# The bias of the attention scores: written into the score banks by ScalarE instead of added by TensorE products

## What was changed

For all but the first two score steps, the two bias matmuls of a step are gone. ScalarE instead writes the bias of the batch, repeated over two banks and four heads, into `sc[q]` ahead of the products (`fill_scores`), and all three score matmuls accumulate on it. A fill waits until the previous content of `sc[q]` was copied out; the products wait for the fill. ScalarE's order in `body` is also changed: both `normalise2` now stand behind both `xnT_upper`, with `ctx_upper(0)` between them. In `tail` only the fills are added. The set-up makes one batch's bias rows instead of two.

```diff
+                def fill_scores(t, q):
+                    if not has(I, 0) or (is_fixed(I) and g == 0 and t == 0):
+                        return
+                    act.wait_ge(scores_ready, g * 4 + (2 * t + q - 1))
+                    stand_alone(act)
+                    keys_of = bias[:, batch, :].unsqueeze(1).unsqueeze(1)
+                    act.activation(sc[q][:, :, 0:QK].rearrange("p m (h k) -> p m h k", h=QH),
+                                   keys_of.to_broadcast([P, 2, QH, KEYS]), ACT.Copy).then_inc(sc_filled, 1)
...
             def body(I, batch, batch1):
+                fill_scores(0, 0)
+                fill_scores(0, 1)
                 pt_upper(0)
                 scores_out(0, 0)
                 pt_upper(1)
+                fill_scores(1, 0)
                 scores_out(0, 1)
                 pt_upper(2)
+                fill_scores(1, 1)
                 scores_out(1, 0)
-                normalise2(0)
                 pt_upper(3)
                 scores_out(1, 1)
                 xnT_upper(0)
+                xnT_upper(1)
+                normalise2(0)
+                ctx_upper(0)
                 normalise2(1)
-                xnT_upper(1)
-                ctx_upper(0)
                 exponentials(0)
                 pt_upper(4)
...
                 def scores(t, q):
-                    if is_fixed(I):
-                        wait(pe, scores_ready, g * 4 + 2 * t + q - 1)
-                    else:
-                        pe.wait_ge(scores_ready, g * 4 + (2 * t + q - 1))
+                    first = is_fixed(I) and g == 0 and t == 0
+                    if not first:
+                        pe.wait_ge(sc_filled, g * 4 + (2 * t + q - 1))
                     for mm in range(2):
                         m = 2 * q + mm
-                        pe.matmul(sc[q][:, mm, 0:QK], ones_r[:, :], bias_parts[:, batch, :],
-                                  start=True, stop=False, skip_group_check=True)
+                        if first:
+                            pe.matmul(sc[q][:, mm, 0:QK], ones_r[:, :], bias_parts, start=True, stop=False,
+                                      skip_group_check=True)
                         last = three(sc[q][:, mm, 0:QK], qT, KB, lambda z: z[:, m, t * P:(t + 1) * P],
                                      lambda z: z[:, batch, m, :], False, True)
```

More of the change, by code:

```diff
@@ L215, in flamingo_block @@
         tgbo = A("tgbo", [P, D])
-        bias_parts = A("bias_parts", [P, BATCH, QK], F32R)
+        bias = A("bias", [P, BATCH, KEYS])
         keys = A("keys", [P, 2, BATCH])
@@ L273, in flamingo_block @@
         gw_rows = row[0][0:NE, 1, 0:D]
-        bias = row[1][:, 1, 64:64 + BATCH * KEYS].rearrange("p (b k) -> p b k", b=BATCH)
+        bias_parts = ctxT[0][:, :, :].rearrange("p c k -> p (c k)")[:, 0:QK]
         ktmp = [s_flat[0][:, DC * D + 2 * P:DC * D + 2 * P + BATCH * KEYS],
@@ L329, in flamingo_block @@
         scores_ready = sem("scores_ready")
+        sc_filled = sem("sc_filled")
         max_ready = sem("max_ready")
@@ L931, in gate_exponentials @@
                         act.activation(ex[:, :, :], lm[:, :, :], ACT.Exp).then_inc(gate_exp, 1)
-                return pt_upper, scores_out, exponentials, xnT_upper, h2T_copy, ctx_upper, q_upper, normalise2, normalise_x, gate_exponentials
+                return (pt_upper, scores_out, exponentials, xnT_upper, h2T_copy, ctx_upper, q_upper, normalise2, normalise_x,
+                        gate_exponentials, fill_scores)
             def body(I, batch, batch1):
-                pt_upper, scores_out, exponentials, xnT_upper, h2T_copy, ctx_upper, q_upper, normalise2, normalise_x, gate_exponentials = stages(I, batch, batch1)
+                (pt_upper, scores_out, exponentials, xnT_upper, h2T_copy, ctx_upper, q_upper, normalise2, normalise_x,
+                 gate_exponentials, fill_scores) = stages(I, batch, batch1)
+                fill_scores(0, 0)
+                fill_scores(0, 1)
                 pt_upper(0)
@@ L962, in tail @@
             def tail(last, after, end):
-                pt_upper, scores_out, exponentials, _, h2T_copy, ctx_upper, _, normalise2, _, gate_exponentials = last
+                pt_upper, scores_out, exponentials, _, h2T_copy, ctx_upper, _, normalise2, _, gate_exponentials, fill_scores = last
+                fill_scores(0, 0)
+                fill_scores(0, 1)
                 pt_upper(0)
@@ L983, in tail @@
                 split1(0, 16)
-                pt_upper, _, _, _, h2T_copy, ctx_upper, _, normalise2, _, gate_exponentials = after
+                pt_upper, _, _, _, h2T_copy, ctx_upper, _, normalise2, _, gate_exponentials, _ = after
                 for j in range(6):
@@ L993, in tail @@
                 h2T_copy(1)
-                _, _, _, _, h2T_copy_end, _, _, normalise2, _, gate_exponentials_end = end
+                _, _, _, _, h2T_copy_end, _, _, normalise2, _, gate_exponentials_end, _ = end
                 normalise2(0)
@@ L1134, in _ @@
             small(dve.memset(bias[:, :, :], PADDED))
-            small(dve.memset(bias_parts[:, :, :].bitcast(F32), 0.0))
+            small(dve.memset(bias_parts.bitcast(F32), 0.0))
             def row_stats(g, st, mv, ve, stats, var, scaled):
@@ L1175, in sides @@
                 dve.wait_ge(consts_made, 2)
[L1176 to L1179, removed]
+                low, both = ktmp[0][0:2, 0:KEYS], bias_parts[0:2, 0:KEYS]
+                small(dve.tensor_copy(both, bias[0:2, 0, :]))
+                small(dve.tensor_tensor(low, bias[0:2, 0, :], both.bitcast(F32), ALU.subtract))
                 small(dve.tensor_scalar(both, both.bitcast(F32), ident[0:2, 0:1], None, ALU.mult))
@@ L1182, in sides @@
                 for hh in range(1, QH):
-                    small(dve.tensor_copy(bias_parts[0:2, :, hh * KEYS:(hh + 1) * KEYS], both.bitcast(F32)))
+                    small(dve.tensor_copy(bias_parts[0:2, hh * KEYS:(hh + 1) * KEYS], both.bitcast(F32)))
                 dve.wait_ge(gates_made, 1)
```

## What the kernel has to compute

```python
q = (tgt @ Wq_w.T + Wq_b).reshape(b, sq, NUM_HEADS, HEAD_DIM)
scores = jnp.einsum('bthd,bshd->bhts', q, k * scale)
scores = scores + attn_bias[:, None, None, :]
pad = jnp.where(memory_key_padding_mask, 0.0, -jnp.inf)
scores = scores + pad[:, None, None, :]
attn = jax.nn.softmax(scores, axis=-1)
ctx = jnp.einsum('bhts,bshd->bthd', attn, v)
out = ctx.reshape(b, sq, EMBED_DIM) @ out_w.T + out_b
...
x = x + jnp.tanh(g_xattn[0]) * out     # then layer norm, gate, top-1 experts
```

## Where the time went without the edit

| | before |
|---|---|
| time, median of 3 executions | 1168.0 us (1163.98 to 1168.11) |
| profiled execution: its own time, and its span | 1166.52 us, span 1164.8 us |
| PE busy | 1091.6 us (94%) |
| DVE busy | 696.7 us (60%) |
| ACT busy | 517.7 us (44%) |
| POOL busy | 314.7 us (27%) |
| share of PE in the chain that ended last | 88% |
| granted TensorE clock, mean | 0.975 |
| stretch 100 to 411 us (bodies in steady state): PE, DVE, ACT, POOL busy | 308.16, 242.95, 184.13, 194.45 us |

### Profiler output for the unedited kernel

How to read it: one execution, slowest core, us unless ns; L and a number is a source line. 1 busy time by engine, 2 the same in 40 slices (tenths; PEclk the granted TensorE clock), 3 DMA queues, 4 the chain that set the end, 5 groups by cost and what they waited for, 6 DMA issues and landing times.

```text
span 1164.8 us, 20387 instructions
## 1 busy us (share of the span) xinstructions
PE 1091.6 (94%) x6864; PEld 993.8 (85%) x6864; DVE 696.7 (60%) x1220; ACT 517.7 (44%) x794; POOL 314.7 (27%) x397
## 2 busy tenths in 40 slices
PE   5879999999999999858999899999999999999996
PEld 4678999999999999646888899988989999998985
DVE  5657787778777777724437653356733453336763
ACT  2445665565555665523424633324523322323551
POOL 3045666666666666540001000001000010001000
PEclk9989999999999999967999999999999999999998
DMA  8921222111122211124243552227462225224640
GB/s 309 380 81 55 73 75 73 73 72 74 73 68 85 76 63 48 48 95 169 75 144 124 203 194 75 74 76 244 159 207 73 73 78 164 74 74 147 226 155 17
DMA packets 66594, 135.25 MB, mean 116 GB/s; under 512 B 4166, under 2 KB 4434, under 8 KB 66446
## 3 DMA queue, kind: packets, MB, share of 16 engines
q1 hardware_dynamic: 60677, 120.03, 30.1%
q0 software_dynamic: 4720, 12.83, 2.9%
q10 hardware_dynamic: 1048, 0.45, 0.1%
HBM read 101.51 MB, written 34.49 MB: 117 GB/s over the span
## 4 chain that ended last, share of the span: by engine, by line
PE 88%; DVE 3%; issue 3%; DMA 2%; ACT 2%; POOL 1%; ACTq 0%; SPq 0%; POOLq 0%; DVEq 0%
PE sc L1625 13%; PE sc L1627 12%; PE sc L1626 12%; PE acc L1625 12%; PE acc L1627 12%; PE acc L1626 12%; PE tp L1647 4%; PE sc L1667 2%; PE tp L1682 1%; DMA raw_w<-in_L_xattn_Wkv_w_dram 1%; PE tp L1627 1%; PE tp L1626 1%; PE tp L1625 1%; PE tp L1720 1%; PE tp L1859 1%
## 5 line engine op out<-in xcount | busy, mean ns | idle before, releaser
L1033 ACT ACTIVATE hid<-sc,b1T 128x320 f32<-128x320 f32 (+2 forms) x169 | 88.0, 523 | 313.4 <-PE sc L1627 240.0
L792 POOL DMA_INDIRECT out_dram<-xr x27 | 27.1, 1003 | 610.5 <-DVE xr L1538 605.0
L1479 DVE CAST hidT1h<-hid 128x256 fp32r<-128x256 f32 (+2 forms) x64 | 24.7, 385 | 140.2 <-ACT hid L1033 137.1
L657 POOL TENSOR_TENSOR s<-s,mx 128x1232 f32<-128x1232 f32 x32 | 72.4, 2263 | 41.0 <-DVE mx L1260 40.9
L666 POOL TENSOR_TENSOR s<-s,rden 128x1232 f32<-128x1232 f32 x32 | 72.0, 2252 | 28.6 <-DVE rden L1309 28.6
L1625 PE MATMUL acc<-xnTl,WqTh 128*128 128x256 f32 x256 | 74.9, 293 | 3.3 <-DVE xnTl L1317 3.3
L1627 PE MATMUL acc<-xnTh,WqTh 128*128 128x256 f32 x256 | 72.5, 283 | 0.0
L1626 PE MATMUL acc<-xnTh,WqTl 128*128 128x256 f32 x256 | 72.4, 283 | 0.0
L1479 DVE CAST hidT0h<-hid 128x256 fp32r<-128x256 f32 (+2 forms) x64 | 24.8, 387 | 78.6 <-ACT hid L1033 78.6
L1647 PE MATMUL tp<-ident,s 128*128 128x128 f32 x384 | 59.0, 278 | 8.8 <-POOL s L666 5.9
L864 ACT ACTIVATE PT0h<-tp 128x512 fp32r<-128x512 f32 x48 | 28.5, 595 | 85.2 <-PE tp L1647 85.2
(11 more groups left out here) (292 smaller groups left out, 3656.3 us busy)
## 6 DMA issues: line engine op xcount, KB each, us to landing
raw_w<-in_L_ffn_w_dram SPq DMA_DIRECT2D x64, 1024.0 KB, 6.7
dispatched_rows<-row SPq DMA_DIRECT2D x1, 10320.0 KB, 40.5
xr<-dispatched_rows SPq DMA_DIRECT2D x7, 1290.0 KB, 8.2
x_in<-in_x_dram SPq DMA_DIRECT2D x16, 512.0 KB, 4.9
row<-in_x_dram SPq DMA_DIRECT2D x16, 512.0 KB, 3.8
out_dram<-row SPq DMA_DIRECT2D x16, 512.0 KB, 2.8
raw_w<-in_L_xattn_Wkv_w_dram SPq DMA_DIRECT2D x2, 1024.0 KB, 13.3
b2b<-in_L_ffn_b_dram SPq DMA_DIRECT2D x8, 256.0 KB, 3.9
```

The costliest lines, as they stand in the source:

```text
L657: pool.tensor_tensor(st, st, mx[p][:, t, :].unsqueeze(2).to_broadcast([P, HEADS, KEYS]), ALU.subtract).then_inc(s_shifted, 1)
L792: pool.indirect_dma_start(out_flat, bass.IndirectOffsetOnAxis(ap=xr[odd][:, b, C_TOK:C_TOK + 1].bitcast(I32), axis=0), xr[odd][:, b, 0:D], ...
L1033: act.activation(dst, up_out(j, k, h, alone), ACT.Relu, bias=b1T[:, bass.ds(col + j, 1)]).then_inc(hid_made, 2 // parts_of(k))
L1479: dve.tensor_copy(hi, hid_of(j, k)).then_inc(hid_hi, 1)
```

## Forecast, written ahead of the run

TensorE was taken to bound the first phase (busy 308 of 311 us); 10 to 12 us lost in 13 bodies, less 1.5 to 2 us given back, made about +9 us: 1177 us, range 1166 to 1184 us.

## Timing with the edit

Change in run time: +2.6%.

The changed kernel takes 1196.36 us (1195.19 to 1197.83), the one before 1168.05 us. The ratio is 1.0258, with a 95% interval of 1.0238 to 1.0278: about 28 us slower, where 9 us were forecast.

A forecast was written before the change was run, and what follows sets the result against it.

The forecast's parts named there:

- The late second norm: Bodies holding both stages: h2_t(0) starts 1.2 us later behind normalise2(1), net 0.75 to 0.9 us lost in each of 13.
- the last fill of a body: Score steps of a body: the last fill may cost about 0.1 us of what the shorter last two steps give.
- The removed products: Score steps: two matmuls fewer save 0.28 us a step, 1.1 us a body, about 17 us if all counted.
- the half saved ahead of `probs_t(2)`: First two score steps of a body: their saved 0.56 us turn into a longer wait for VectorE's lower half.
- the other half: Last two score steps of a body: their saved 0.56 us arrive, less about 0.1 us for the last fill.
- the sum, "about +9 us": Whole kernel: 10 to 12 us lost in 13 bodies, 1.5 to 2 us given back elsewhere, about +9 us.
- the bodies without a second norm and the tail: Two bodies without the second norm, and the tail: they give back 1.5 to 2 us.
- The other side: VectorE's chain moves up, h2_t(0) waits less, most of 17 us arrive: about 1155 us; faster by over 0.5% given 0.1.

## Review

### Why the prediction was right in its sign and wrong in its size

The forecast was 1177 us, slower by about 9, with 1184 us as the upper bound; measured were 1196.36 us.

**Main cause.** ScalarE's new order puts `normalise2(1)` (half of the second layer norm) behind `ctx_upper(0)`, which makes `h2_t(0)` on TensorE (the transposes of that norm's output) late, and in half of the longer bodies of the first phase the clock then falls to half for about 3.4 us. With that reordering alone and the bias products kept the kernel took 1197.63 us (1.0282 times the kernel before); with the fills alone (the writes of the bias by ScalarE) and the old order it took 1174.25 us (1.0066). The two do not add up, because behind the late norm the shorter scores do count: twelve bodies grew by 30.2 us with the reordering alone and by 21.3 us with both.

**The late second norm.** The forecast said that `h2_t(0)` would lose 0.75 to 0.9 us a body, net of what the shorter scores give. Right, at its upper end: bodies at the full clock went from 27.31 to 28.22 us, 0.91 us more. With the reordering alone the loss was 1.27 us, where 1.2 us had been worked out. One size in it was too small: the last fill of a body was put at about 0.1 us and holds the products of the fourth score step for 0.23 us.

**The removed products.** It said that the half saved ahead of `probs_t(2)`, the third transposes of a body, would turn into a longer wait for VectorE. Right: that wait grew from 0.22 to 0.78 us, and these transposes start 3.57 us behind the first ones of the body, against 3.56 before. In the old order the other half isn't earned either: with the fills alone twelve bodies took 327.02 us against 327.66.

**The step that failed: the sum, "about +9 us", priced the change by the waits in a body alone.** It put TensorE's clock and the experts' phase at nothing, without a reason. Both lie outside the dependencies that the forecast followed.

- *The clock, about 10 us.* In half of the bodies after, TensorE's granted clock falls from 2.4 to 1.2 GHz for about 3.4 us right behind the 16 gate products of eight columns, and such a body takes 29.94 us and not 28.22: 6 x 1.72 us in twelve bodies. It isn't the new wait that does it: with that wait filled by other matmuls the same bodies had the same falls. It goes with the longer body: the kernel before with nothing but about 1 us of extra matmuls in each body had falls in six of twelve too. And it needs the narrow products: with each of them 64 columns wide the changed kernel had no fall in these bodies and took 1187.31 us, 9.05 us less. Bodies of 27.3 us mostly escaped: none of twelve fell before, none with the fills alone, one with the fills alone and 92 idle matmuls put behind the phase. Why is open; that the gate products of these bodies mostly come at a harmless moment fits, but no run moved them without making the body longer. The Trainium skill, "TensorE: Matmul & The Clock Gate", Part 1, says that the low clock is the default, released by activity, and that the monitor runs free of the kernel. The traces agree in so far as the same gate products are followed by a fall in some bodies and not in others; that the free-running monitor is the reason is not shown. The trace of before held a hint that a short lull of TensorE can cost the clock: 0.4 us into the last projection but one, for which TensorE had waited 1.94 us, the clock fell to half for 3.41 us (475.60 to 479.01 us).
- *The place of the code, about 8 us.* The change takes 92 matmuls out of TensorE's program ahead of the code of the second phase, the experts'. That phase went from 612.69 to 620.74 us with the same work, with waits of up to 2.8 us on TensorE that no operand explains. With the fills, the old order and 92 idle matmuls put back between the phases it took 612.64 us, against 621.82 us without them. Not every shift costs: with 99 more matmuls in the program of the kernel before it took 613.9 us. The Trainium skill, "Runtime: NRT & Kernel Launch", section "Instruction fetch mechanics", tells that an engine's program is fetched in blocks by DMA and that a taken branch out of the fetched part has to wait for a fetch. The profile before agrees on the blocks (89 packets of the instruction queue carry 1.46 MB, 16.4 KB each), and the experts' code branches by block count beside 1 MB weight transfers. The waits fit fetches too: each of the five waits of over 1.3 us at which the profile names nothing (two before, three after) has one such packet that starts 2.4 to 2.9 us ahead of its end, while the phase has 65 of them, one in 9.4 us. That the waits are these fetches, held up by the weight transfers, was not shown by itself; that the place of the code decides is shown by the matmuls put back.

Together: 12 x 0.91 = 10.9 us of waits and 6 x 1.72 = 10.3 us of clock in the twelve bodies, 0.5 us net outside them, and 8.1 us in the experts' phase make the 29.8 us between the two profiled spans. The forecast had the first of these and took 1.5 to 2 us off it for the bodies without a second norm and the tail.

**The other side.** The strongest way to a faster kernel was that VectorE's chain would move up with the shorter scores. It doesn't: with the fills alone the wait for it grew as forecast. The rest of the gain was lost as well, to the last fill (0.23 us) and to VectorE's lower half of the transposed x, for which `h2_t(0)` then waited (0.17 us named).

### What to carry to other kernels

Where an in-order engine gets a reordering together with new work, price the two apart: here the fills alone changed twelve bodies by 0.6 us, and the moved normalisations alone cost as much as the whole change. When the pitch of a repeated body changes, look for sparse stretches of TensorE in it (products of a few columns): a clock that fell in none of twelve bodies at one pitch fell in half of them at another. Making those products wider can be nearly free: eight times the columns took 1.89 us here and not 1.84. A change in one phase of an unrolled kernel also moves the code of the phases behind it, so compare the phases one by one before crediting a few microseconds to the change.

### What the runs showed of the hardware

- The clock fell to half in six of twelve bodies in which TensorE had an instruction under way for 346 of 349 us, each time right behind sixteen products of eight columns (1.84 us); with these products 64 columns wide (1.89 us) it fell in none of twelve bodies of 28.3 us.
- The clock also fell 0.4 us into a projection for which TensorE had waited 1.93 us, in the first phase of the kernel with the wide products, with no gate products in front of it.
- Taking 92 matmuls out of, or putting them back into, TensorE's program changed the length of a later phase of 613 us by 8 to 9 us with no change of its work; adding 99 changed it by about 1 us.
- A ScalarE write of 128 x 616 from SBUF to two PSUM banks, with operands repeated by a zero step, took 0.687 us, as the copy out of them did (0.686 us).
- Matmuls of eight columns took 0.21 us each at the low clock (92 in 19.8 us), against 0.115 us at the full one (16 in 1.84 us).
